# Layer 1 of a two-layer graph kernel: three PSUM banks for expanded Q rows, two groups' sums in one bank, column numbers read from SBUF

## The chip, the cores and the metric

One Trainium2 chip, one NeuronCore. The time is device microseconds of one launch. The kernel before takes 2080.26 us (median of 3 runs, 2078.18 to 2082.84).

## What is computed

A graph of 6,250 nodes of 128 numbers each and 106,250 directed edges sorted by destination passes through two layers, each of the form x = x + layer(relu(layernorm(x))). Layer 0 is a weighted sum over edges. Layer 1, which the change touches, computes one message per edge, chooses its weights by the edge's type (4 types), sums the messages at their destination and runs a GRU cell:

```python
for t in range(n_types):
    h = relu(concat(x[src], x[dst]) @ W1[t] + b1[t])
    m = h @ W2[t] + b2[t]
    msgs += where(edge_type == t, m, 0)
agg = segment_sum(msgs, dst)
...                       # GRU gates of agg and x: r, z, n
return (1 - z) * n + z * x
```

W1 is split in two: P = h @ W1[t][:128] and Q = h @ W1[t][128:] + b1[t] are computed once per node and type, and stored in DRAM (`p_tab`, `q_tab`). An edge's hidden vector is then relu(P[src, t] + Q[dst, t]), and W2 is applied after the sum over edges.

## The kernel before, in words

The edges lie in tiles of 128 (one edge to a partition); 799 tiles are walked in 200 groups of four (`GT`=4). The loops of an edge to its own node are computed apart. Since edges are sorted by destination, two tiles (`PR`=2) touch only a window of 32 nodes, so 32 x 4 types = 128 key columns.

Each engine runs its own instruction list, a loop over steps g, and engines meet only through semaphores. Layer 1's lists are the functions `f1_pool`, `f1_sp`, `f1_dve`, `f1_act`, `f1_pe`. For one group g:

- POOL (`f1_pool`, L2072) issues four indirect DMAs, one per tile, which gather 128 rows of `p_tab`. Their targets form a ring of 12 groups (`R1`) over the tiles G, edge, g_more and rows. Before it refills a slot, POOL waits on `out1`, the count of groups summed.
- SP (`f1_sp`) loads the window's Q rows (`qwin`, four slots) and, for every two groups, the edges' keys as rows (`key_rows`, in the tiles nodew and nodehot).
- DVE makes two one-hot arrays (`hots`): `hot` (L2133, edges on partitions) compares column numbers with each edge's key; `hotT` (L2138, keys on partitions) compares the key rows with the partition's number. In the kernel before, the column numbers are `iota_p`, the first 128 columns of PSUM bank 1, copied there from the SBUF tile `iota` at the start of layer 0 (L1523).
- PE (`expand`, L2244) multiplies the window's Q rows by hotT, which gives each edge its Q row, in PSUM bank 2 or 3.
- DVE (`total`, L2146) adds the gathered P rows to them; ACT (`relu`, L2201) applies relu in place.
- PE (`sums`, L2255) multiplies the result by `hot`, in bank 4 or 5; `out1` counts it. DVE (`add_up`, L2179) adds the two pairs' 128 x 128 sums into `accs`.

The order in a list is written out by hand. In a step g of the kernel before, DVE does total(g+1), hots(g+3), add_up(g-1), then parts of the node update; PE does expand(g+2), sums(g), then parts of the node update; ACT does relu(g+1).

The node update (a GRU) works on chunks of 125 nodes, 50 in all. Chunk c begins at the group `READY1[c]` that can have completed it, and its parts follow at fixed distances in steps: on PE `agg_of` (L2268 to L2270, +1), `gates_of` (L2279 to L2282, +3) and `turned` (L2288, +8); on DVE `candidate` (L2154 and L2155, +5), `blend` (L2159 to L2161, +7) and `add_x` (L2166, +9). The last four values of READY1 are 189, 193, 196 and 200; the last three chunks are 47, 48 and 49. `gates_of(c)` on PE waits for `candidate(c-1)`; `gates(c)` on ACT (L2213, L2214) waits for `gates_of(c)` and for `blend(c-1)`; `agg_of(c)` waits for `gates(c-1)`.

Layer 0 runs ahead of this with lists of its own; its POOL gathers are at L1502, and its DVE list has, in `loop_messages`, a sum of two SBUF tiles over 125 x 512 numbers (L1585), followed by four clamps with a per-partition scale (L1587). PE fills banks 5 and 7 for it with P and Q rows; L1635 adds the bias row to the latter. In layer 0 the column numbers are read from bank 1 too (L1536), and the change leaves that as it is.

Of the kernel before, what the change touches and what calls it, by code (L numbers as in the profile page):

```python
# [17 lines left out]
P = 128  # L18
WIN = 32
GT = 4  # L20
PR = 2
GP = GT // PR
NG = 4
# [8 lines left out]
def gnn_program(nc, x, src, dst, etype, eweight, W0, b0, W1, b1, W2, b2, Wih, Whh, bih, bhh, out):  # L32
    N, D = x.shape
    E = src.shape[0]
    T = W1.shape[0]
    KEYS = WIN * T
# [52 lines left out]
    with ExitStack() as ctx:  # L89
# [22 lines left out]
        HT = 3  # L112
# [5 lines left out]
        key_t = sb("key_t", [P, NT])  # L118
# [23 lines left out]
        iota = sb("iota", [P, KEYS])  # L142
# [61 lines left out]
        NGRP = -(-NTF // GT)  # L204
# [156 lines left out]
        def bcast(ap, n):  # L361
            return ap.unsqueeze(2).to_broadcast([ap.shape[0], ap.shape[1], n])

        def mid(ap, n):
            return ap.unsqueeze(1).to_broadcast([ap.shape[0], n, ap.shape[1]])
# [1687 lines left out]
                loops_stored(p)  # L2053

        PQ_STORED = 16 + 32 * NCH

        def f1_pool(eng):
            eng.wait_ge(s["out0"], NOCT)
# [66 lines left out]
        def f1_dve(eng):  # L2125
            dve_gate_bias(eng)
            for k in ("st_p", "st_q"):
                eng.wait_ge(s[k], PQ_STORED)

            def hots(g):  # L2130
                if g >= NG:
                    eng.wait_ge(s["out1"], g - NG + 1)
                eng.tensor_tensor(hot[:, g % NG], mid(iota_p, GT), bcast(key_t[:, g * GT:(g + 1) * GT], KEYS), ALU.is_equal)  # L2133
                o, half = divmod(g, 2)
                eng.wait_ge(s_k[o % 2], 16 * (o // 2 + 1))
                if g >= HT:
                    eng.wait_ge(s["exp1"], g - HT + 1)
                eng.tensor_scalar(hotT[:, g % HT, :], key_rows[o % 2][:, half * GT * P:(half + 1) * GT * P], part[:, :], None,  # L2138
                                  ALU.is_equal).then_inc(s["hot1"], 1)

            def total(g):
                eng.wait_ge(s["exp1"], g + 1)
                eng.wait_ge(s_g1[g % R1], gathered1(g))
                got = pb[2 + g % 2][:, :].rearrange("p (t d) -> p t d", d=D)
                n = min(GT, NTF - g * GT)
                eng.tensor_tensor(slot1(g % R1)[:, 0:n], got[:, 0:n], slot1(g % R1)[:, 0:n], ALU.add).then_inc(s["sum1"], 1)  # L2146

            d, n_, z, r = gru[:, 4, :], gru[:, 3, :], gru[:, 2, :], gru[:, 1, :]

            def candidate(c):  # L2150
                eng.wait_ge(s["u_rz"], c + 1)
                if c:
                    eng.wait_ge(s["u_out"], c)
                seq(eng, eng.scalar_tensor_tensor(d, pb[7][:, 128:128 + CW], bg[:, 5:6], r, ALU.add, ALU.mult))  # L2154
                eng.tensor_tensor(d, pb[7][:, 0:CW], d, ALU.add).then_inc(s["u_pre"], 1)  # L2155

            def blend(c):
                eng.wait_ge(s["u_tanh"], c + 1)
                seq(eng, eng.tensor_tensor(d, h1b[:, c % 3, :], n_, ALU.subtract))  # L2159
                seq(eng, eng.tensor_tensor(d, d, z, ALU.mult))  # L2160
                eng.tensor_tensor(d, d, n_, ALU.add).then_inc(s["u_new"], 1)  # L2161

            def add_x(c):
                eng.wait_ge(s["u_out"], c + 1)
                eng.wait_ge(s["upd_st"], c * 16 + 16)
                eng.tensor_tensor(o_st[0:CW, :], pb[0][0:CW, 0:D], xs[0:CW, c, 0:D], ALU.add).then_inc(s["u_add"], 1)  # L2166

            def add_up(g):
                if g == 0:
                    eng.wait_ge(s["zeroed"], 2)  # L2170
                    eng.wait_ge(s["c_pe"], NCH)
                if g % NG == 0:
                    base[:] = bases(eng, g * GP, NG * GP)
                eng.wait_ge(s["out1"], g + 1)
                for p in range(GP):
                    if g or p:
                        eng.wait_ge(s["acc1"], g * GP + p)
                    a = accs[:, bass.ds(base[g % NG * GP + p] * T, KEYS)]
                    eng.tensor_tensor(a, pb[4 + g % 2][:, p * KEYS:(p + 1) * KEYS], a, ALU.add).then_inc(s["acc1"], 1)  # L2179

            base = []
            for g in range(-3, STEPS1):
                if 0 <= g + 1 < NGRP:
                    total(g + 1)
                if g + 3 < NGRP:
                    hots(g + 3)
                if 0 <= g - 1 < NGRP:
                    add_up(g - 1)
                if (c := chunk_at(g, U_ADD)) is not None:
                    add_x(c)  # L2190
                if (c := chunk_at(g, U_PRE)) is not None:
                    candidate(c)
                if (c := chunk_at(g, U_NEW)) is not None:
                    blend(c)
# [38 lines left out]
        def f1_pe(eng):  # L2233
            eng.wait_ge(s["acc0"], NOCT)
            for k, n in (("c_h1", NUNIT), ("c_pe", NCH), ("c_qe", NUNIT), ("c_lc", NCH), ("c_la", NUNIT)):
                eng.wait_ge(s[k], n)

            def expand(g):
                eng.wait_ge(s["hot1"], g + 1)
                eng.wait_ge(s_q[g % NG], 16 * GP * (g // NG + 1))  # L2240
                if g >= 2:
                    eng.wait_ge(s["sum1"], g - 1)
                for t in range(min(GT, NTF - g * GT)):
                    ins = eng.matmul(pb[2 + g % 2][:, t * D:(t + 1) * D], hotT[:, g % HT, t * P:(t + 1) * P],  # L2244
                                     qwin[:, g % NG, t // PR, :], start=True, stop=True)
                ins.then_inc(s["exp1"], 1)

            def sums(g):
                eng.wait_ge(s["relu1"], g + 1)
                if g >= 2:  # L2250
                    eng.wait_ge(s["acc1"], (g - 1) * GP)
                last = min(GT, NTF - g * GT) - 1
                for t in range(last + 1):
                    p = t // PR
                    ins = eng.matmul(pb[4 + g % 2][:, p * KEYS:(p + 1) * KEYS], slot1(g % R1)[:, t, :], hot[:, g % NG, t, :],  # L2255
                                     start=t % PR == 0, stop=t % PR == PR - 1 or t == last)
                ins.then_inc(s["out1"], 1)

            agg, d = gru[:, 0, :], gru[:, 4, :]

            def agg_of(c):
                eng.wait_ge(s["acc1"], ready(c) * GP)
                eng.wait_ge(s_ld[c % 3], 48 * (c // 3 + 1))
                if c:
                    eng.wait_ge(s["u_rz"], c)
                keys = accs[:, c * CW * T:(c + 1) * CW * T].rearrange("p (n t) -> p t n", t=T)
                for t in range(T):
                    eng.matmul(pb[6][:, 0:CW], w2[:, t, :], keys[:, t, :], start=(t == 0), stop=False)  # L2268
                eng.matmul(pb[6][:, 0:CW], ident[:, :], a_in[:, c % 2, :], start=False, stop=False)
                eng.matmul(pb[6][:, 0:CW], b2s[:, :], cntb[0:T, c % 2, :], start=False, stop=True).then_inc(s["u_agg"], 1)  # L2270

            def gates_of(c):
                h = h1b[:, c % 3, :]
                eng.wait_ge(s["u_aggc"], c + 1)
                if c:
                    eng.wait_ge(s["u_pre"], c)
                for k in range(2):
                    o = pb[6][:, 128 * (k + 1):128 * (k + 1) + CW]
                    eng.matmul(o, wih[:, k, :], agg, start=True, stop=False)  # L2279
                    eng.matmul(o, whh[:, k, :], h, start=False, stop=True)  # L2280
                eng.matmul(pb[7][:, 0:CW], wih[:, 2, :], agg, start=True, stop=True)
                eng.matmul(pb[7][:, 128:128 + CW], whh[:, 2, :], h, start=True, stop=True).then_inc(s["u_gate"], 1)  # L2282

            def turned(c):
                eng.wait_ge(s["u_new"], c + 1)
                if c:
                    eng.wait_ge(s["u_add"], c)
                eng.transpose(pb[0][0:CW, 0:D], d, ident[:, :]).then_inc(s["u_out"], 1)  # L2288

            for g in range(-2, STEPS1):  # L2290
                if g + 2 < NGRP:
                    expand(g + 2)
                if 0 <= g < NGRP:
                    sums(g)
                if (c := chunk_at(g, U_OUT)) is not None:
                    turned(c)
                if (c := chunk_at(g, U_AGG)) is not None:
                    agg_of(c)
                if (c := chunk_at(g, U_GATE)) is not None:
                    gates_of(c)  # L2300
# [100 lines left out]
```

## Time and profile before

| | |
|---|---|
| median of 3 runs | 2080.26 us |
| the profiled execution | 2078.94 us |
| its span, first to last instruction | 2077.2 us |
| POOL busy | 1540.7 us, 74% |
| PE busy | 1305.3 us, 63% |
| DVE busy | 1028.2 us, 49% |
| ACT busy | 581.0 us, 28% |
| mean granted TensorE clock | 0.802 of full speed |

Busy shares are averages over both layers. POOL's gathers do not move data on POOL: a busy interval there is the time in which it prepares one DMA. In a timeline a row gives the start in us from the start of the span, the length in us, the engine, line, operation, output<-inputs, their shapes and a count; in brackets, the idle time just ahead of it and what ended that.

### The profile page before, as it was taken

To read this page: it belongs to the slowest core of one execution; us is meant where nothing else is said; L and a number is where in the kernel's file an instruction comes from. 1 tells how busy PE (TensorE), PEld (TensorE's weight loads), DVE (VectorE), ACT (ScalarE), POOL (GpSimd) and SP (SyncE) were. 2 spreads that over 40 slices of the span, in tenths; PEclk is the share of its full clock that TensorE was granted. 3 is DMA by queue.
4 is the path that set the end of the run, shared out by engine and by line. 5 is a ranking of instruction groups with operands and counts; after the bars stand their busy time and mean duration, and the time that the engine had idled before them with its cause. 6 is when DMAs were issued, how large, how long until landed. Compare 5 with 4: busy or idle time off the path is not lost.

```text
span 2077.2 us, 25296 instructions
## 1 busy us (share of the span) xinstructions
PE 1305.3 (63%) x7170; PEld 1142.5 (55%) x7170; DVE 1028.2 (49%) x2901; ACT 581.0 (28%) x1541; POOL 1540.7 (74%) x1613
## 2 busy tenths in 40 slices
PE   1245556666655566666666766667676777677676
PEld 0244445545544455444556666666676676666666
DVE  8796344344343343534444455555555554554454
ACT  0644333333333333343431111111111111111111
POOL 6777777777777777777757777777777777777774
PEclk9766776776787777776778888898889878889987
DMA  6412333333333343433344444444444444444442
GB/s 158 120 48 76 81 91 105 84 99 93 85 99 92 85 107 88 109 96 97 102 132 115 118 111 118 113 120 115 112 114 113 115 121 112 114 115 121 116 110 60
DMA packets 192018, 217.15 MB, mean 105 GB/s; under 512 B 66434, under 2 KB 138959, under 8 KB 191373
## 3 DMA queue, kind: packets, MB, share of 16 engines
q0 software_dynamic: 51136, 104.83, 20.5%
q1 hardware_dynamic: 139493, 109.85, 18.8%
q8 instruction: 61, 1.00, 0.2%
q10 hardware_dynamic: 1244, 0.79, 0.2%
q14 instruction: 84, 0.69, 0.1%
HBM read 176.55 MB, written 38.75 MB: 104 GB/s over the span
## 4 chain that ended last, share of the span: by engine, by line
POOL 68%; issue 23%; DVE 5%; ACT 1%; PE 1%; DMA 1%; SPq 0%; DVEq 0%; POOLq 0%; ACTq 0%
POOL accs L1502 32%; POOL G L2072 12%; POOL edge L2072 12%; POOL g_more L2072 6%; POOL rows L2072 6%; ACT accs L1733 1%; DVE accs L782 1%; DVE rows L863 0%; DVE accs L1536 0%; DMA accs<-in_dst_dram 0%; PE bank L1853 0%; DVE G L1547 0%; ACT hot L1733 0%; PE bank L1892 0%; DMA accs<-h_tab,src_t 0%
## 5 line engine op out<-in xcount | busy, mean ns | idle before, releaser
L1502 POOL DMA_INDIRECT accs<-h_tab,src_t x743 | 717.5, 966 | 228.2 <-issue 227.6
L1853 PE MATMUL bank<-accs 128*125 128x138 f32 x1598 | 320.1, 364 | 389.2 <-ACT accs L1722 321.5
L1853 PEld LDWEIGHTS bank<-accs 128*125 128x125 f32 x1598 | 281.4, 253 | 447.6 <-ACT accs L1722 241.8
L2244 PE MATMUL bank<-qwin,hotT 128*128 128x128 f32 x1598 | 275.4, 325 | 288.4 <-DVE hotT L2138 280.3
L2244 PEld LDWEIGHTS bank<-qwin,hotT 128*128 128x128 f32 x1598 | 234.4, 226 | 321.3 <-DVE hotT L2138 309.1
L1722 ACT ACTIVATE accs<-accs,edge 128x128 f32<-128x128 f32 x743 | 236.1, 390 | 517.8 <-DMA accs<-h_tab,src_t 517.6
L2072 POOL DMA_INDIRECT G<-p_tab,src_t x272 | 258.3, 949 | 99.1 <-issue 82.6
L2072 POOL DMA_INDIRECT edge<-p_tab,src_t x271 | 257.5, 950 | 82.6 <-issue 82.0
L1532 DVE COPY accs<-edge 128x16 f32<-128x16 f32 x100 | 20.3, 203 | 361.2 <-PE bank L1853 361.1
L2072 POOL DMA_INDIRECT g_more<-p_tab,src_t x128 | 121.8, 952 | 39.0 <-issue 39.0
L2072 POOL DMA_INDIRECT rows<-p_tab,src_t x128 | 121.2, 947 | 39.0 <-issue 39.0
L2133 DVE TENSOR_TENSOR hot<-bank,key_t 128x512 f32<-128x512 f32 x200 | 136.2, 681 | 1.1 <-DMA q_tab<-hot 1.1
L2179 DVE TENSOR_TENSOR accs<-bank,accs 128x128 f32 x400 | 114.6, 287 | 29.3 <-DVE accs L2179 0.7
L2146 DVE TENSOR_TENSOR G<-bank,G 128x512 f32<-128x512 f32 x68 | 47.0, 691 | 146.9 <-DMA G<-p_tab,src_t 144.6
L2146 DVE TENSOR_TENSOR edge<-bank,edge 128x512 f32<-128x512 f32 x68 | 46.8, 689 | 146.6 <-DMA edge<-p_tab,src_t 145.3
L1536 DVE TENSOR_TENSOR accs<-bank,edge 128x1000 f32<-128x1000 f32 x100 | 118.9, 1189 | 0.0
L2201 ACT ACTIVATE edge<-edge 128x512 f32<-128x512 f32 x68 | 42.8, 630 | 207.2 <-DVE edge L2146 207.1
L2201 ACT ACTIVATE G<-G 128x512 f32<-128x512 f32 x68 | 42.8, 630 | 200.3 <-DVE G L2146 200.2
L2268 PE MATMUL bank<-accs,w 128*128 128x125 f32 x400 | 98.2, 402 | 0.9 <-ACT st L2214 0.8
L2255 PE MATMUL bank<-hot,edge 128*128 128x128 f32 x542 | 90.0, 321 | 3.3 <-ACT edge L2201 2.7
L2255 PE MATMUL bank<-hot,G 128*128 128x128 f32 x544 | 88.0, 315 | 1.6 <-ACT G L2201 1.6
L2255 PEld LDWEIGHTS bank<-hot,edge 128*128 128x128 f32 x542 | 84.3, 237 | 3.6 <-ACT edge L2201 3.6
(240 smaller groups left out, 2234.3 us busy)
## 6 DMA issues: line engine op xcount, KB each, us to landing
qwin<-q_tab SPq DMA_DIRECT2D x400, 64.0 KB
nodew<-key_tab SPq DMA_DIRECT2D x50, 256.0 KB, 3.6
nodehot<-key_tab SPq DMA_DIRECT2D x50, 256.0 KB
accs<-h_tab,src_t POOLq DMA_INDIRECT x743, 2.5
p_tab<-st SPq DMA_DIRECT2D x25, 224.0 KB
q_tab<-st SPq DMA_DIRECT2D x25, 224.0 KB
p_tab<-hot SPq DMA_DIRECT2D x25, 224.0 KB
q_tab<-hot SPq DMA_DIRECT2D x25, 224.0 KB
```

The source lines that it names most:

```text
L1502: eng.indirect_dma_start(slot0(o % R0)[:, t, 0:D], None, table, bass.IndirectOffsetOnAxis(src_t[:, k:k + 1], 0)).then_inc(s_g0[o % R0][t / ...
L1536: eng.tensor_tensor(ones_of(o % HR), mid(iota_p[:, 0:CW], TO), bcast(rel_t[:, cols], CW), ALU.is_equal).then_inc(s["hot0"], 1)
L1722: ins = eng.activation(G0[:, t, 0:D], row, ACT.Copy, scale=w2_t[:, o * TO + t, 0:1])
L1853: ins = eng.matmul(pb[SUM_BANK[o % len(SUM_BANK)]][0:CW, 0:FW], ones_of(o % HR)[:, t, :], slot0(o % R0)[:, t, :], start=t == 0, stop=t == ...
L2072: eng.indirect_dma_start(slot1(g % R1)[:, t, :], None, p_rows, bass.IndirectOffsetOnAxis(src4_t[:, k:k + 1], 0)).then_inc(s_g1[g % R1], 16)
L2133: eng.tensor_tensor(hot[:, g % NG], mid(iota_p, GT), bcast(key_t[:, g * GT:(g + 1) * GT], KEYS), ALU.is_equal)
L2146: eng.tensor_tensor(slot1(g % R1)[:, 0:n], got[:, 0:n], slot1(g % R1)[:, 0:n], ALU.add).then_inc(s["sum1"], 1)
L2179: eng.tensor_tensor(a, pb[4 + g % 2][:, p * KEYS:(p + 1) * KEYS], a, ALU.add).then_inc(s["acc1"], 1)
L2201: eng.activation(slot1(g % R1), slot1(g % R1), ACT.Relu).then_inc(s["relu1"], 1)
L2244: ins = eng.matmul(pb[2 + g % 2][:, t * D:(t + 1) * D], hotT[:, g % HT, t * P:(t + 1) * P], qwin[:, g % NG, t // PR, :], start=True, stop= ...
L2255: ins = eng.matmul(pb[4 + g % 2][:, p * KEYS:(p + 1) * KEYS], slot1(g % R1)[:, t, :], hot[:, g % NG, t, :], start=t % PR == 0, stop=t % PR ...
L2268: eng.matmul(pb[6][:, 0:CW], w2[:, t, :], keys[:, t, :], start=(t == 0), stop=False)
```

## The change

Three edits, all in layer 1. (1) Expanded Q rows rotate over banks 2, 3 and 1 (`EXP_BANK`), and PE expands group g+3 in step g instead of g+2. (2) The sums of groups 2k and 2k+1 lie in the two halves of bank 4 or 5; DVE adds two groups up in every even step (four additions) and none in odd ones. (3) `hot` is compared with `iota` in SBUF, since bank 1 no longer holds the column numbers.

```diff
+        EXP_BANK = (2, 3, 1)
+
+        def expanded(g):
+            return pb[EXP_BANK[g % len(EXP_BANK)]]
+
+        def summed_keys(g, p):
+            return pb[4 + g // 2 % 2][:, (g % 2 * GP + p) * KEYS:(g % 2 * GP + p + 1) * KEYS]
...
-                eng.tensor_tensor(hot[:, g % NG], mid(iota_p, GT), bcast(key_t[:, g * GT:(g + 1) * GT], KEYS), ALU.is_equal)
+                eng.tensor_tensor(hot[:, g % NG], mid(iota[:, :], GT), bcast(key_t[:, g * GT:(g + 1) * GT], KEYS), ALU.is_equal)
...
-                got = pb[2 + g % 2][:, :].rearrange("p (t d) -> p t d", d=D)
+                got = expanded(g)[:, :].rearrange("p (t d) -> p t d", d=D)
...
-                eng.wait_ge(s["out1"], g + 1)
+                eng.wait_ge(s["out1"], 2 * (g // 2) + 2)
...
-                    eng.tensor_tensor(a, pb[4 + g % 2][:, p * KEYS:(p + 1) * KEYS], a, ALU.add).then_inc(s["acc1"], 1)
+                    eng.tensor_tensor(a, summed_keys(g, p), a, ALU.add).then_inc(s["acc1"], 1)
...
-                if 0 <= g - 1 < NGRP:
+                if 0 <= g - 2 < NGRP and g % 2 == 0:
+                    add_up(g - 2)
                     add_up(g - 1)
...
-                if g >= 2:
-                    eng.wait_ge(s["sum1"], g - 1)
+                if g >= len(EXP_BANK):
+                    eng.wait_ge(s["sum1"], g - len(EXP_BANK) + 1)
...
-                if g >= 2:
-                    eng.wait_ge(s["acc1"], (g - 1) * GP)
+                if g >= 4 and g % 2 == 0:
+                    eng.wait_ge(s["acc1"], (g - 2) * GP)
...
-            for g in range(-2, STEPS1):
-                if g + 2 < NGRP:
-                    expand(g + 2)
+            for g in range(-3, STEPS1):
+                if 0 <= g + 3 < NGRP:
+                    expand(g + 3)
```

## Rows read from the trace of the kernel before

**Rows 1.** The chain that ended last, by line, 1051 to 2053.6 us.
```profile
by line: POOL G L2072 25.8%; POOL edge L2072 25.0%; issue 24.2%; POOL g_more L2072 12.1%; POOL rows L2072 12.1%; DMA edge<-p_tab,src_t 0.6%; POOLq L89 0.1%; PE bank L2244 0.1%; PE bank L2255 0.1%; DVE hotT L2138 0.0%; DVE edge L2146 0.0%; D
```

**Rows 2.** Groups on POOL, 1051 to 2054 us: busy us, mean ns, idle before.
```profile
L2072 POOL DMA_INDIRECT G<-p_tab,src_t x272 | 258.3, 949 | 99.1 <-issue 82.6 <-DMA p_tab<-hot 16.5
L2072 POOL DMA_INDIRECT edge<-p_tab,src_t x271 | 257.5, 950 | 82.6 <-issue 82.0 <-PE bank L2255 0.6
L2072 POOL DMA_INDIRECT g_more<-p_tab,src_t x128 | 121.8, 952 | 39.0 <-issue 39.0
```

**Rows 3.** Instructions by line: duration ns min/median/max; first L2072 and L2133 (1060 to 2045 us), then L1585.
```profile
L2072 POOL DMA_INDIRECT G<-p_tab,src_t x266: 940/945/1189, 1059.1 to 2033.8; - x133
...
L2133 DVE TENSOR_TENSOR hot<-bank,key_t x198: 678/680/692, 1073.6 to 2042.7; 128x512 f32<-128x512 f32 x198
...
L1585 DVE TENSOR_TENSOR rows<-hot x25: 691/693/694, 238.8 to 1055.5; 125x512 f32<-125x512 f32 x25
```

**Rows 4.** Timeline in layer 0, around two sums of SBUF tiles (L1585).
```profile
1020.72 0.69 DVE L1585 TENSOR_TENSOR rows<-hot 125x512 f32<-125x512 f32 x1
1020.92 1.32 POOL L1502 DMA_INDIRECT accs<-h_tab,src_t  x1 [0.30 <-issue]
...
1022.27 0.67 DVE L1585 TENSOR_TENSOR rows<-st 125x512 f32<-125x512 f32 x1
1022.54 1.22 POOL L1502 DMA_INDIRECT accs<-h_tab,src_t  x1 [0.30 <-issue]
```

**Rows 5.** Timeline in layer 1: an SBUF difference of 128x125 beside a gather.
```profile
1276.22 0.28 DVE L2159 TENSOR_TENSOR st<-h1b,st 128x125 f32<-128x125 f32 x1
1276.26 1.06 POOL L2072 DMA_INDIRECT g_more<-p_tab,src_t  x1 [0.30 <-issue]
```

**Rows 6.** Timeline in layer 1: `hot` from PSUM beside gathers, three of 106 places.
```profile
1073.62 0.68 DVE L2133 TENSOR_TENSOR hot<-bank,key_t 128x512 f32<-128x512 f32 x1
1074.13 0.94 POOL L2072 DMA_INDIRECT edge<-p_tab,src_t  x1 [0.30 <-issue]
...
1131.06 0.68 DVE L2133 TENSOR_TENSOR hot<-bank,key_t 128x512 f32<-128x512 f32 x1
...
1131.18 0.94 POOL L2072 DMA_INDIRECT G<-p_tab,src_t  x1 [0.30 <-issue]
...
2047.06 0.68 DVE L2133 TENSOR_TENSOR hot<-bank,key_t 128x512 f32<-128x512 f32 x1
...
2047.57 0.94 POOL L2072 DMA_INDIRECT edge<-p_tab,src_t  x1 [0.30 <-issue]
```

**Rows 7.** The group of PE's expansions, 1050 to 2077 us, columns as in Rows 2.
```profile
L2244 PE MATMUL bank<-qwin,hotT 128*128 128x128 f32 x1598 | 275.4, 325 | 288.4 <-DVE hotT L2138 280.3 <-DMA qwin<-q_tab 7.7
```

**Rows 8.** Stretch of 100 us: length, then busy us of PE, PEld, DVE, ACT, POOL.
```profile
1500.00:1600.00 100.00, 69.72 (x445) 65.66 (x445) 51.76 (x130) 18.70 (x40) 75.77 (x80) 0.88 0.44 115
```

**Rows 9.** Timeline of the last microseconds.
```profile
2052.58 0.94 POOL L2072 DMA_INDIRECT edge<-p_tab,src_t  x1 [0.30 <-issue]
...
2056.17 0.56 DVE L2146 TENSOR_TENSOR edge<-bank,edge 128x384 f32<-128x384 f32 x1 [2.59 <-DMA edge<-p_tab,src_t]
2056.65 0.72 DVE L2179 TENSOR_TENSOR accs<-bank,accs 128x128 f32 x2
...
2057.85 0.29 DVE L2155 TENSOR_TENSOR st<-bank,st 128x125 f32<-128x125 f32 x1
...
2058.29 0.46 PE L2279 MATMUL bank<-st,wih 128*128 128x125 f32 x2
...
2060.27 0.29 DVE L2161 TENSOR_TENSOR st<-st 128x125 f32<-128x125 f32 x1
...
2060.91 0.37 ACT L2213 ACTIVATE st<-bank,brz 128x125 f32<-128x125 f32 x1 [2.34 <-PE bank L2282]
...
2061.68 2.10 PE L2268 MATMUL bank<-accs,w 128*128 128x125 f32 x8 [0.49 <-ACT st L2214]
...
2071.45 0.29 DVE L2166 TENSOR_TENSOR st<-bank,xs 125x128 f32<-125x128 f32 x1 [0.47 <-PE bank L2288]
```

More of the change, by code:

```diff
@@ L2240, in expand @@
                 eng.wait_ge(s_q[g % NG], 16 * GP * (g // NG + 1))
-                if g >= 2:
-                    eng.wait_ge(s["sum1"], g - 1)
+                if g >= len(EXP_BANK):
+                    eng.wait_ge(s["sum1"], g - len(EXP_BANK) + 1)
                 for t in range(min(GT, NTF - g * GT)):
-                    ins = eng.matmul(pb[2 + g % 2][:, t * D:(t + 1) * D], hotT[:, g % HT, t * P:(t + 1) * P],
+                    ins = eng.matmul(expanded(g)[:, t * D:(t + 1) * D], hotT[:, g % HT, t * P:(t + 1) * P],
                                      qwin[:, g % NG, t // PR, :], start=True, stop=True)
@@ L2254, in sums @@
                     p = t // PR
-                    ins = eng.matmul(pb[4 + g % 2][:, p * KEYS:(p + 1) * KEYS], slot1(g % R1)[:, t, :], hot[:, g % NG, t, :],
+                    ins = eng.matmul(summed_keys(g, p), slot1(g % R1)[:, t, :], hot[:, g % NG, t, :],
                                      start=t % PR == 0, stop=t % PR == PR - 1 or t == last)
```

## The prediction, made before the changed kernel was run

> **What bounds the kernel now.** I read the busy table first, then the chain of waits for the layer that is changed, then POOL's groups, then single instructions in the timeline. The busy table puts POOL first and no engine near full, which says little over two layers. The chain over 1051 to 2053.6 us is plain: nearly all of it is POOL's gathers and the "issue" gaps between them [rows 1]. The reader is to see that no DVE or PE line has a share above 0.1%. POOL's groups say the same: 799 gathers (the fourth tile's group repeats the third's, 128 at 947 ns), idle 0.30 us ahead of each, and only 0.6 us of idle time laid to PE, that is to a ring slot not yet free [rows 2]. A gather and its gap take 0.944 + 0.305 = 1.249 us; 799 of them are 998 us of the 1002 from the first to the last. So in layer 1 only three things count: how long POOL takes over one gather, whether it ever waits for a slot, and what follows the last gather.
>
> **Edit 1, three banks and expansion one step earlier.** It adds no instruction. It takes a bank wait from PE, but PE's expansions wait for hotT, 280 us in all, and for no bank [rows 7]. What remains binding is hotT of group g+3, which DVE makes after total(g+1). Since sums(g) now stands behind expand(g+3) and no longer behind expand(g+2), it comes one group later, 4 x 1.249 = 5.0 us. ACT's relu and the expansion itself stay where they are, and so do SP's windows, which are released by expansions. POOL would see it through `out1`. Group 199 gets its total at 2056.17 and its sums within 3 us [rows 9]; group 187, twelve groups and 60 us ahead of it, was then summed by 1999, and its slot is refilled from 2050.1 (two gathers before 2052.58). The ring has about 50 us to spare and loses 5: nothing, with 5 us as the price for each place where the cover were gone. PE is busy 70 us of 100, DVE 52 [rows 8], so neither becomes the bound by changing order. Cost taken: 0, bounds -0.6 (the one wait for a slot) and +5.
>
> **Edit 2, two groups per bank.** Again 400 additions, four in even steps, none in odd. Queued behind its wait for `out1` on DVE are the node update's parts and the next total. The wait asks for sums(g-1), issued a step earlier, so it is normally met. PE's agg_of(c), where READY1[c] is odd, now needs additions of its own step; they come right after the hotT for which PE's expand in that step waits anyway, while PE still has eight expansion and eight sum matmuls to do. In the steady part all this lies under POOL: 0. At the end it does not.
>
> The end, by [rows 9]: the last gather starts at 2052.58, its total at 2056.17. DVE then adds one group (0.72 us, two additions), does add_x, and candidate(47) ends at 2058.14, which releases gates_of(48) on PE at 2058.29. After the change step 198 adds two groups there: candidate(47) ends 0.7 to 0.8 us later, and gates_of(48) follows it. Then step 200 adds groups 198 and 199 together. Both versions have by then the same additions behind them, so blend(47), which ended at 2060.56, also ends some 0.8 to 1.0 us later. ACT's gates(48) (2060.91) need both; agg_of(49) (2061.68) needs them; from there to the end nothing changes. I take +1.0 us. The bounds are +0.4 (the two parts overlap with PE's own pieces) and +5: in the last steps PE does each group's sums a step later, beside the parts of chunks 47 and 48, and if it does not catch up by 2057 us the whole 5.0 us of a group stay at the end.
>
> **Edit 3, column numbers from SBUF.** This looks like the least of the three and is the one that I charge for. The comparison's own length hardly moves: 680 ns with one PSUM input, and a sum of two SBUF tiles of 512 columns takes 693 [rows 3]; 200 x 13 ns on DVE are hidden. But `hot` becomes an instruction that reads two SBUF tiles, and these hold up POOL. In [rows 4] the first L1585 runs from 1020.72 to 1021.41, across the start of a gather at 1020.92; that gather takes 1.32 us and not 0.94, and ends 0.82 us after L1585 does. The second ends at 1022.94; its gather ends at 1023.76, again 0.82 later. The 128-column difference of [rows 5] (exact to the ns: -37 to +244 around the start) makes its gather 1.06. A gather of ordinary length ends 0.944 after it starts. So the rule is: a two-SBUF-input instruction that starts before a gather (at least some 37 ns) and is still running 0.127 us (0.944 - 0.817) into it makes that gather longer by its own end minus the gather's start minus 0.127. One that starts inside a gather costs nothing. Applied to all 50 L1585, the rule finds 28 collisions and 7.12 us; the records show 7.13 us. The same geometry with `hot` from PSUM costs nothing now: [rows 6] shows the first, a large and the last of 106 such places, all with gathers of 0.94.
>
> The Trainium skill ("SBUF — State Buffer", section "SBUF: two separate sides") says that DVE and GpSimd share a port pair as an exclusive lock, which a DVE instruction with two SBUF inputs also takes, though only against a GpSimd instruction that reads SBUF. The rows agree, collision by collision: were the rule read so that preparing a DMA is no such reading, edit 3 would cost nothing, and the sum would be +1.
>
> Now the price. Put a `hot` of 0.69 us in the place of each of the 200 present ones. 106 start at least 0.037 us ahead of a gather and reach more than 0.127 us into it: the first costs 1073.62 + 0.69 - 1074.13 - 0.13 = 0.06 us, the one at 1131.06 costs 0.44, the last 0.06. Their sum is 17.7 us, 0.167 each, and since POOL is the chain, it moves the end one for one. A delay does not heal itself: total(g+1), and with it hot, starts when the last gather of its group lands, so its distance to POOL's next gathers stays what it was. The DVE delays by POOL in the other direction (an L1585 begins late when a gather is reading) are under DVE's cover. If starts fell evenly over POOL's period, the window of 0.56 - 0.04 = 0.52 us out of 1.249 would catch 42%, at 0.26 each: 22 us. If only starts 0.08 or more ahead counted, where all records agree, it were 13.7. Edit 2 shifts phases a little in both directions, since even steps are longer on DVE; replaying POOL's period with totals drawn from the present distances gives 12 to 20 for these cases. The outer bounds are 0 (no collision) and 200 x 0.56 = 112 us (every one at its worst). I take 17.5.
>
> **Sum.** 2078.94 of the profiled execution + 17.5 + 1.0 = 2097.4. The profiled execution lies 1.3 us under the median of the runs; against that median the same sum gives 2098.8. I forecast 2098.5 us.
>
> **Rivals.**
>
> A. No collision (ends not slower). The mechanism is that `iota` is one row of 128 numbers, read four times over, and key_t is read with a stride of 0, so that the second input may not occupy what L1585's does; or that it is the sum and not a comparison that collides. Against it: the difference L2159 collides at 128 columns too, so neither operation nor size is special. It decides if no gather beside a `hot` is above 0.96 us. Time: 2080.3 + 1.0 = 2081.
>
> B. The phases move onto the collision. `hot` starts most often 0.6 to 0.9 us after a gather's start (101 of 200), and the costly starts lie at 0.69 to 1.21. A shift of all landings by 0.3 us would put most of them there, with 0.3 us each: 2080 + 60 at the worst, about 2118 for half. For it: when a gather is lengthened its own data leave later. Against it: totals spread over a microsecond and more, so a common shift is unlikely.
>
> C. Faster. Present collisions of hotT and of blend cost POOL 799 x 0.0057 = 4.5 us (the mean of 950 over 944 in rows 2); pairing the additions moves blend and could spare some, and A would have to hold as well. Time: 2080.3 + 1 - 4.5 = 2077, and at best the edge of a measurable gain.
>
> D. The order of PE tells in the tail, +5 in place of +1. It rides on the forecast and gives 2103.
>
> **How the numbers follow.** The forecast with D in it has 0.79, A 0.12, B 0.06, C 0.03. The forecast's own range is +10 to +27: 2090 to 2107. To hold the time 8 times in 10 it needs some room on both sides, for lucky phases below and part of B above, and A is left out: 2086 to 2110. What can be told from no change is 0.2%, 4.2 us. Faster by more than that: 0.03. Within it: 0.12, which is A. Slower: 0.85.
>
> **What would show it.** Right: the mean of a layer-1 gather rises from 950 to some 970 ns, with maxima near 1.46 us and each long gather ending 0.82 us after a `hot`; about half of the `hot`s do so; the last gather starts some 17 us later while layer 0 keeps its time; L2133 stays near 0.69; from the last gather's start to the end of the span, 24.6 us now, it is about a microsecond more. Wrong: gathers at 950 with the end unmoved (A); idle time on POOL laid to L2255 (edit 1's cover gone); long gathers that end with no `hot`.

## The result: 21 us slower

The changed kernel takes 2102.37 us (median of 6 runs, 2099.34 to 2104.56) against 2081.25 us for the kernel before (6 runs, 2078.18 to 2082.84). The ratio is 1.0102, 95% interval 1.0089 to 1.0115: slower by 1.0%, some 21 us. The forecast was 2098.5 us, 18.2 over the median then shown; the measured time lies 3.9 us above it and inside its range of 2090 to 2107. Its profiled execution takes 2100.48 us, its span is 2098.7 us, 21.5 more than before.

The busy table and POOL's layer-1 groups of the changed kernel (busy us, mean ns, idle before), which answer to [rows 2]:

```profile
PE 1302.1 (62%) x7170; PEld 1137.3 (54%) x7170; DVE 1040.4 (50%) x2901; ACT 575.7 (27%) x1541; POOL 1561.2 (74%) x1613
...
L2079 POOL DMA_INDIRECT edge<-p_tab,src_t x271 | 265.8, 981 | 82.6 <-issue 82.3 <-PE bank L2263 0.3
L2079 POOL DMA_INDIRECT G<-p_tab,src_t x272 | 264.3, 972 | 99.2 <-issue 82.6 <-DMA p_tab<-hot 16.6
L2079 POOL DMA_INDIRECT g_more<-p_tab,src_t x128 | 125.6, 981 | 39.0 <-issue 39.0
L2079 POOL DMA_INDIRECT rows<-p_tab,src_t x128 | 124.5, 972 | 39.0 <-issue 39.0
```

The four groups were 758.8 us busy and are 780.2, 21.4 more, with the same number of gathers and the same idle time. The ring is not the reason: idle time laid to PE fell from 0.6 to 0.3 us. POOL simply takes longer over some gathers, 976 ns in the mean and not 950. The layer's first gather starts at 1050.83 us (before 1051.53), the last at 2073.22 (before 2052.58); the end follows 25.4 us after that (before 24.6). Gathers and what follows them make the whole difference: 21.4 - 0.7 + 0.8.

What a lengthened gather looks like, in the timeline of the changed kernel (start us, length us), answering to [rows 6]; then the minimum, median and maximum in ns of two gather groups and of `hot`:

```profile
1569.12 0.68 DVE L2140 TENSOR_TENSOR hot<-iota,key_t 128x512 f32<-128x512 f32 x1
1569.17 1.45 POOL L2079 DMA_INDIRECT edge<-p_tab,src_t  x1 [0.30 <-issue]
...
L2079 POOL DMA_INDIRECT edge<-p_tab,src_t x262: 940/945/1449, 1070.8 to 2061.5; - x131
L2079 POOL DMA_INDIRECT g_more<-p_tab,src_t x128: 940/945/1448, 1091.8 to 2023.4; - x128
...
L2140 DVE TENSOR_TENSOR hot<-iota,key_t x197: 680/681/754, 1072.6 to 2057.2; 128x512 f32<-128x512 f32 x197
```

`hot` ends at 1569.80, the gather at 1570.62, 0.82 us later. The median gather is untouched at 945; the maximum went from 1189 to 1449. `hot` itself is as short as before. So a view that lists DVE's costs shows nothing of this edit, and the price stands in another engine's rows.

Each gather over 955 ns can be laid to the DVE instruction after whose end it ends, by 0.817 us (an instruction that was running beside the gather's start) or by 0.118 us (see the last section). Times over 944 ns, summed over the 799 gathers of layer 1:

| us (gathers) | hot | hotT | blend | all |
|---|---|---|---|---|
| kernel before | 0 | 3.53 (33) | 0.85 (16) | 4.5 |
| changed | 20.24 (90) | 5.46 (36) | 0.01 (1) | 25.9 |

### The profile page after: what moved, and what is told of

Same layout as the page of the kernel before. It is cut to its first block, busy times and chain, and to the rows that moved or that the text cites. A ratio compares the mean times of both kernels' runs of the same rounds, so it can differ in the third digit from the quotient of the medians.

```text
span 2098.7 us, 25196 instructions
## 1 busy us (share of the span) xinstructions
PE 1302.1 (62%) x7170; PEld 1137.3 (54%) x7170; DVE 1040.4 (50%) x2901; ACT 575.7 (27%) x1541; POOL 1561.2 (74%) x1613
## 4 chain that ended last, share of the span: by engine, by line
POOL 71%; issue 23%; DVE 2%; ACT 1%; DMA 1%; PE 1%; SPq 0%; DVEq 0%; POOLq 0%; ACTq 0%
POOL accs L1502 34%; POOL G L2079 13%; POOL edge L2079 12%; POOL g_more L2079 6%; POOL rows L2079 6%; ACT accs L1733 1%; DVE rows L863 0%; DMA accs<-in_dst_dram 0%; ACT accs L1710 0%; DMA edge<-p_tab,src_t 0%; ACT hot L1733 0%; DMA accs<-h_tab,src_t 0%; PE bank L1892 0%; DMA h_tab<-h1b 0%; DMA h_tab<-nodew 0%
## 5 line engine op out<-in xcount | busy, mean ns | idle before, releaser
L2252 PE MATMUL bank<-qwin,hotT 128*128 128x128 f32 x1598 | 264.7, 316 | 319.5 <-DVE hotT L2145 311.6
L2252 PEld LDWEIGHTS bank<-qwin,hotT 128*128 128x128 f32 x1598 | 222.7, 216 | 353.0 <-DVE hotT L2145 341.8
L2079 POOL DMA_INDIRECT G<-p_tab,src_t x272 | 264.3, 972 | 99.2 <-issue 82.6
L2079 POOL DMA_INDIRECT edge<-p_tab,src_t x271 | 265.8, 981 | 82.6 <-issue 82.3
L2140 DVE TENSOR_TENSOR hot<-iota,key_t 128x512 f32<-128x512 f32 x200 | 137.1, 685 | 41.3 <-PE bank L2263 40.2
L1536 DVE TENSOR_TENSOR accs<-bank,edge 128x1000 f32<-128x1000 f32 x100 | 118.9, 1189 | 0.0
L2221 ACT ACTIVATE st<-bank,brz 128x125 f32<-128x125 f32 x50 | 18.3, 367 | 253.4 <-PE bank L2290 227.1
L2276 PEld LDWEIGHTS bank<-accs,w 128*128 128x128 f32 x400 | 81.2, 230 | 4.0 <-issue 0.6
L2263 PEld LDWEIGHTS bank<-hot,G 128*128 128x128 f32 x544 | 82.4, 232 | 0.0
```

The source lines that it names most:

```text
L1536: eng.tensor_tensor(ones_of(o % HR), mid(iota_p[:, 0:CW], TO), bcast(rel_t[:, cols], CW), ALU.is_equal).then_inc(s["hot0"], 1)
L2079: eng.indirect_dma_start(slot1(g % R1)[:, t, :], None, p_rows, bass.IndirectOffsetOnAxis(src4_t[:, k:k + 1], 0)).then_inc(s_g1[g % R1], 16)
L2140: eng.tensor_tensor(hot[:, g % NG], mid(iota[:, :], GT), bcast(key_t[:, g * GT:(g + 1) * GT], KEYS), ALU.is_equal)
L2252: ins = eng.matmul(expanded(g)[:, t * D:(t + 1) * D], hotT[:, g % HT, t * P:(t + 1) * P], qwin[:, g % NG, t // PR, :], start=True, stop=True)
L2263: ins = eng.matmul(summed_keys(g, p), slot1(g % R1)[:, t, :], hot[:, g % NG, t, :], start=t % PR == 0, stop=t % PR == PR - 1 or t == last)
```

## The experiments

Each ratio is to executions of the kernel before on the same chip, taken together with the run. The runs fall into three such sets, in which the kernel before had medians of 2078.28, 2083.03 and 2083.84 us, so medians of different sets are not set side by side. "Excess" is the sum of the table above.

**Edit 3 alone.** The kernel before with one line changed.

```diff
-                eng.tensor_tensor(hot[:, g % NG], mid(iota_p, GT), ...
+                eng.tensor_tensor(hot[:, g % NG], mid(iota[:, :], GT), ...
```

> The kernel before with edit 3 alone: hot is compared with the column numbers in SBUF. Collision theory: the 106 places counted in the trace of before cost 17.7 us, so 2081.3 + 17.7 = 2099, gathers at 972 ns mean, tail unchanged at 24.6 us. If the changed kernel's extra 3 to 4 us come from phases that edit 1 moved, this run is 3 to 4 us faster than the changed kernel; if they come from feedback of the collisions on themselves, it is as slow as it, near 2101 to 2102. Rival (orders, not SBUF): 2081.

Measured: 2098.83 us, ratio 1.0099 (1.0081 to 1.0116). POOL's groups:

```profile
L2072 POOL DMA_INDIRECT edge<-p_tab,src_t x271 | 265.1, 978 | 82.6 <-issue 82.3 <-PE bank L2255 0.3
L2072 POOL DMA_INDIRECT G<-p_tab,src_t x272 | 262.6, 965 | 99.4 <-issue 82.6 <-DMA p_tab<-hot 16.8
L2072 POOL DMA_INDIRECT rows<-p_tab,src_t x128 | 125.0, 977 | 39.0 <-issue 39.0
L2072 POOL DMA_INDIRECT g_more<-p_tab,src_t x128 | 124.0, 969 | 39.0 <-issue 39.0
```

One edit of one operand gives nearly all of the slowdown. The mean is 972 ns as expected, the excess 22.5 us, of which `hot` has 19.5 in 108 gathers (expected 17.7 in 106) and hotT 2.8. The span is 17.7 us longer than before.

**Edits 1 and 2 without edit 3.** Bank 1 is needed for the column numbers, so PE's new order runs with two expansion banks.

```diff
-        EXP_BANK = (2, 3, 1)
+        EXP_BANK = (2, 3)
...
-                eng.tensor_tensor(hot[:, g % NG], mid(iota[:, :], GT), ...
+                eng.tensor_tensor(hot[:, g % NG], mid(iota_p, GT), ...
```

> The changed kernel with PE's new order and the paired additions kept, but the column numbers read from PSUM bank 1 again, so that expansions rotate over banks 2 and 3 only (expand(g+3) waits for hotT of g+3 anyway, which comes after the total that frees its bank). Collision theory: the hot line lengthens no gather; layer-1 excess falls from 25.9 us to 4.5 to 6.5 us, and the time lies within 0.2% of the kernel before, about 1 to 3 us over it (tail +0.8). Rival (order and pairing cost the time): about 20 us over the kernel before.

Measured: ratio 1.0021 (1.0012 to 1.0031), about 4 us, excess 6.8 us: none by `hot`, 6.8 by hotT in 56 gathers. Two of POOL's four groups (busy, mean ns, idle before):

```profile
L2079 POOL DMA_INDIRECT G<-p_tab,src_t x272 | 259.1, 952 | 99.2 <-issue 82.6 <-DMA p_tab<-hot 16.6
L2079 POOL DMA_INDIRECT edge<-p_tab,src_t x271 | 257.9, 952 | 82.6 <-issue 82.3 <-PE bank L2263 0.3
```

The large rival, that the new orders cost the 20 us, is out. But the cost is more than the 1 us that I gave these edits. The third bank together with column numbers in PSUM has no time on record: all eight banks are in use in layer 1, and the version written for it, with the columns in a free part of bank 0, leaves DVE's reads and PE's writes of that bank unordered. So what the third bank does by itself stays open.

**Edit 2 alone, and PE's order alone.** The first is the kernel above with PE's loop back at `expand(g + 2)`, the second the kernel before with this:

```diff
-            for g in range(-2, STEPS1):
-                if g + 2 < NGRP:
-                    expand(g + 2)
+            for g in range(-3, STEPS1):
+                if 0 <= g + 3 < NGRP:
+                    expand(g + 3)
```

> Edit 2 alone: paired sums and additions, PE's old order, column numbers in PSUM. Theory: the tail from the last gather's start is 25.4 us as in the changed kernel instead of 24.6 (so the extra 0.8 us is the pairing's), hot waits for no sums, gathers as in the kernel before; within 0.1% of it. Rival (the tail's 0.8 us come from sums a step later): tail 24.6 us here.

> PE's new order alone (expand(g+3) ahead of sums(g)), two expansion banks, column numbers in PSUM, additions as before. Theory: the 40 us that hot waits for sums in the changed kernel appear here, with no time lost: gathers within 1 us of before in sum, tail 24.6 us, within 0.1% of the kernel before. Rival: the wait shows on the chain, 2 us or more over it.

Measured: pairs alone 1.0011 (1.0003 to 1.0020), excess 7.6 us, of it hotT 5.8; order alone 1.0002 (0.9993 to 1.0010), excess 6.3 us, of it hotT 5.2. What `hot` waits for on DVE, in the order alone, in the changed kernel, and nothing in the pairs alone (groups on DVE; busy, mean ns, idle before and its end):

```profile
L2133 DVE TENSOR_TENSOR hot<-bank,key_t 128x512 f32<-128x512 f32 x199 | 136.0, 683 | 44.2 <-PE bank L2255 43.8
```

```profile
L2140 DVE TENSOR_TENSOR hot<-iota,key_t 128x512 f32<-128x512 f32 x200 | 137.1, 685 | 41.3 <-PE bank L2263 40.2
```

```profile
L2140 DVE TENSOR_TENSOR hot<-bank,key_t 128x512 f32<-128x512 f32 x199 | 135.5, 681 | 0.1
```

So a wait of 44 us in sum is new with PE's order, and no loss of time can be measured beside it. The pairing costs about 2 us, 0.6 to 4.2 by its interval. Which rows make these 2 us is not shown: hotT's collisions are nearly the same in the order alone, 5.2 us, where no time is lost. I had expected gathers in both as in the kernel before (4.5); both missed, by 2 to 3 us. (In the pairs alone 1.5 us of the excess are not collisions: its ordinary gathers have a median of 947 ns and not 944. In the runs that split L1585 or hotT, further on, this part is 1.1 to 1.5 us.)

On the tail the sums do not decide. From the last gather's start to the end it is 26.0 us with pairs and 22.6 with the order, but runs whose tail is that of the kernel before range over 24.2 to 25.7 (seven profiles, that of the kernel before among them). The granted TensorE clock differs there. In the first 8 us after the last gather's start it is 1.00 of full speed (2.4 GHz throughout) in the order alone, in the kernel with both splits (the last experiment), with two banks and in the changed kernel, and 0.67 to 0.89 in the other seven of the eleven profiles (0.88 in the kernel before). The four at 1.00 can be compared. Here are gates_of(48) in the order alone (last gather at 2056.43) and with two banks (last gather at 2052.95):

```profile
2061.88 0.46 PE L2279 MATMUL bank<-st,wih 128*128 128x125 f32 x2
2059.71 0.46 PE L2287 MATMUL bank<-st,wih 128*128 128x125 f32 x2 [1.22 <-DVE st L2162]
```

It begins 5.45 us after the last gather's start in both kernels without pairing, and 6.76 and 6.77 us after it in both with pairing; agg_of(49) begins after 8.58 us twice and after 9.89 and 9.90. At an equal clock the pairing costs 1.3 us on this path, and PE's order nothing.

**The same bytes in four pieces.** Edit 3 alone, with `hot` made by four instructions of 128 columns.

```diff
-                eng.tensor_tensor(hot[:, g % NG], mid(iota[:, :], GT), bcast(key_t[:, g * GT:(g + 1) * GT], KEYS), ALU.is_equal)
+                for t in range(GT):
+                    eng.tensor_tensor(hot[:, g % NG, t, :], iota[:, :],
+                                      key_t[:, g * GT + t:g * GT + t + 1].to_broadcast([P, KEYS]), ALU.is_equal)
```

> The kernel before with edit 3, but hot made by four instructions of 128 columns each instead of one of 512. The same bytes are read from the same places. Collision theory: only a piece's end counts, so of 0.28 us pieces some 90 to 100 span a gather's start and cost 0.06 us each: 5 to 6 us in all, 2086 to 2088 us. Rival (bandwidth: the cost goes with the bytes that DVE reads from SBUF beside POOL): as e2_sbuf_only, 2099.

Measured: ratio 1.0050 (1.0037 to 1.0064), 10 us and not 20. The pieces of `hot` cost 6.6 us (76 gathers), near the 5 to 6 expected, so the cost does not go with the bytes. The rest was not expected: the four take 0.2 us more than the one, hotT starts later by this, and its own collisions rose from 3.5 us in the kernel before to some 10 us. So the time came out at 2090.47 us, above the 2086 to 2088 expected.

**The phase moved on purpose.** Edit 3 alone, with `hot` issued after hotT. Nothing is added or taken away.

```diff
-                eng.tensor_tensor(hot[:, g % NG], mid(iota[:, :], GT), ...
                 ...
                 eng.tensor_scalar(hotT[:, g % HT, :], ...
+                eng.tensor_tensor(hot[:, g % NG], mid(iota[:, :], GT), ....then_inc(s["hot1"], 1)
```

> The kernel before with edit 3 and with hotT made ahead of hot, so that hot starts 0.4 us later after its total. The instructions are the same. Collision theory with fixed landings: moving all 200 starts by 0.4 us in the trace of before raises the sum from 17.7 to 42 us, so about 2120 us (2112 to 2124, some of it given back by feedback). Rival (a cost per byte or per instruction, whatever the phase): as e2_sbuf_only, 2099.

Measured: 2128.49 us, ratio 1.0230 (1.0215 to 1.0245), 48 us over the kernel before. Two costly places of its timeline:

```profile
1509.34 0.48 DVE L2137 TENSOR_SCALAR hotT<-nodehot,part 128x512 f32<-128x512 bf16 x1
1509.73 0.68 DVE L2139 TENSOR_TENSOR hot<-iota,key_t 128x512 f32<-128x512 f32 x1
1509.86 1.38 POOL L2072 DMA_INDIRECT G<-p_tab,src_t  x1 [0.30 <-issue]
...
1513.96 0.68 DVE L2139 TENSOR_TENSOR hot<-iota,key_t 128x512 f32<-128x512 f32 x1
1514.04 1.42 POOL L2072 DMA_INDIRECT G<-p_tab,src_t  x1 [0.30 <-issue]
```

Moving a start by 0.4 us more than doubles the cost, 48.5 us in 117 gathers. The fixed landings of the kernel before had given 42; the measured time lies above the expected range, and nothing was given back. That the collisions themselves moved later starts onto gathers would explain the other 6 us, but is not shown. The rival, a cost by instruction or by byte, is out.

**The rule used to gain, in layer 0.** The kernel before, its sum L1585 in four pieces.

```diff
-                    seq(eng, eng.tensor_tensor(m_rows[:, k, :], p_st(c), q_st(c), ALU.add))
+                    for t in range(T):
+                        ins = eng.tensor_tensor(m_rows[:, k, t * D:(t + 1) * D], p_st(c)[:, t * D:(t + 1) * D],
+                                                q_st(c)[:, t * D:(t + 1) * D], ALU.add)
+                    seq(eng, ins)
```

> The kernel before with one thing changed in layer 0: the sum of two SBUF tiles of 125x512 (L1585) is made by four instructions of 128 columns. In the kernel before its 50 instances lengthen 28 gathers by 7.1 us in all. Collision theory: the pieces' ends by the same rule give 20 to 24 collisions and 1.7 to 1.8 us, so layer 1 starts 5 us earlier and the time is 5 us less (ratio 0.9975). Rival (layer 0's gathers are not its bound where these sums run, or the cost goes with bytes): no difference.

Measured: ratio 0.9987 (0.9977 to 0.9997), some 3 us less and not 5. Its four pieces, and the gather beside them (1.03 us where [rows 4] has 1.32):

```profile
1024.14 0.90 DVE L1586 TENSOR_TENSOR rows<-hot 125x128 f32<-125x128 f32 x4
1024.23 1.03 POOL L1502 DMA_INDIRECT accs<-h_tab,src_t  x1 [0.30 <-issue]
```

The sum now costs 2.5 us (22 gathers) in place of 7.1, but the clamps behind it 1.4 in place of 0.2, since they too start later. 3.4 us are left, near the 3 us timed (0.6 to 4.8 by the interval). The profiled execution itself does not show the gain: its layer 1 begins at 1054.53 us, and not earlier than the 1051.53 of the kernel before. Near the start of layer 0, beside DVE's COPY_PREDICATED instructions of 1.4 us each, this execution has a gather of 4.83 us and one of 3.45, where the kernel before has one of 3.45. In the eleven profiles the start of layer 1 ranges from 1049.6 to 1056.0 us, so the gain rests on the timed executions and on the sum of collisions.

**The rule used on hotT, and both together.**

```diff
-                eng.tensor_scalar(hotT[:, g % HT, :], key_rows[o % 2][:, half * GT * P:(half + 1) * GT * P], part[:, :], None,
-                                  ALU.is_equal).then_inc(s["hot1"], 1)
+                for t in range(GT):
+                    ins = eng.tensor_scalar(hotT[:, g % HT, t * P:(t + 1) * P],
+                                            key_rows[o % 2][:, (half * GT + t) * P:(half * GT + t + 1) * P], part[:, :], None,
+                                            ALU.is_equal)
+                ins.then_inc(s["hot1"], 1)
```

> The kernel before with hotT (0.48 us, one SBUF input, its output in SBUF) made by four instructions of 128 columns. In the kernel before hotT lengthens 33 gathers by 3.5 us: by its read beside a gather's start (ends 0.82 us after it) and by running on at 0.83 us into one. Collision theory: pieces of 0.28 us are too short for the second kind and nearly so for the first; layer-1 excess falls from 4.5 to about 2 us, and the time by 2 to 3 us (ratio 0.999). Rival (more DVE work a group, expansions 0.4 us later, costs something on the chain): slower than before.

> Both splits on the kernel before: L1585 in layer 0 and hotT in layer 1. Collision theory: the two gains add, 3 to 4 us in layer 0 and 2 to 3 us in layer 1, ratio 0.997. Rival: the gains of e4_split_layer0_sum were chance, ratio 1.000.

Measured: hotT alone 0.9986 (0.9974 to 0.9997), excess 3.2 us (2 expected; 1.1 of the 3.2 lie in ordinary gathers); both together 0.9971 (0.9960 to 0.9983), 6 us less than the kernel before. POOL's groups and hotT's, in the kernel with both:

```profile
L2075 POOL DMA_INDIRECT G<-p_tab,src_t x272 | 257.8, 948 | 99.2 <-issue 82.4 <-DMA p_tab<-hot 16.6 <-PE bank L2261 0.3
L2075 POOL DMA_INDIRECT edge<-p_tab,src_t x271 | 257.2, 949 | 82.6 <-issue 82.6
...
L2142 DVE TENSOR_SCALAR hotT<-nodehot,part 128x128 f32<-128x128 bf16 x400 | 91.0, 306 | 0.0
```

DVE spends nearly twice as long on hotT (182 us, before 99) and the kernel is faster: DVE has room and POOL has none. This version beats both kernels.

## Why the prediction was right, and where it was off

*The bound.* Right. Layer 1 is still POOL's gathers end to end.

*Edit 3, the rule and its price.* The mechanism is as predicted: a gather ends 0.82 us after the `hot` that spans its start, and 90 gathers were hit (106 counted). The term was mis-sized: 17.5 us predicted, 20.2 measured in the changed kernel and 19.5 alone. The rule is not what was off. Applied to the changed kernel's own start times it gives 20.3 us, and to the two runs with edit 3 alone (in either order of hot and hotT) 19.4 and 47.9 where their records show 19.5 and 48.5. What was off is the assumption that the starts keep the distances of the trace of before. They did not, and the shifts were not neutral. The collisions themselves and the new wait of `hot` can both shift them; their shares were not separated.

*Edit 1, cost nothing because only POOL's ring sees later sums.* The time is right (1.0002 for the order alone), in part by luck, and the reason was incomplete. `out1` is waited for in a second place, by `hots` on DVE, whose ring of `hot` has four slots; there the later sums cost 40.2 us of waiting in 37 places. I listed the wait's readers by their price on POOL and missed DVE. The wait stays off the chain, but the order comes with 5.2 us of hotT's collisions and not 3.5. In the profile of the order alone the excess is 1.8 us more than before and the tail 2.0 us shorter at its higher granted clock, so the zero is the sum of parts and not the absence of them.

*Edit 2, nothing in the steady part.* This step failed. I put its shifts of phase at nothing. The pairs alone are about 2 us slower in the timed runs, and in the profile hotT's collisions go from 3.5 to 5.8 us (in the changed kernel they are 5.5). Part of the 2 us can be the tail; how they divide stays open.

*The tail, +1.0.* Measured +0.8. The timeline of the changed kernel, answering to [rows 9]:

```profile
2073.22 0.94 POOL L2079 DMA_INDIRECT edge<-p_tab,src_t  x1 [0.30 <-issue]
...
2077.40 0.72 DVE L2186 TENSOR_TENSOR accs<-bank,accs 128x128 f32 x2 [0.29 <-issue]
2078.34 0.73 DVE L2186 TENSOR_TENSOR accs<-bank,accs 128x128 f32 x2 [0.21 <-DVE accs L2186]
...
2079.55 0.29 DVE L2162 TENSOR_TENSOR st<-bank,st 128x125 f32<-128x125 f32 x1
...
2079.99 0.46 PE L2287 MATMUL bank<-st,wih 128*128 128x125 f32 x2 [1.22 <-DVE st L2162]
...
2081.97 0.29 DVE L2168 TENSOR_TENSOR st<-st 128x125 f32<-128x125 f32 x1
...
2083.12 2.00 PE L2276 MATMUL bank<-accs,w 128*128 128x125 f32 x8 [0.43 <-ACT st L2222]
```

Counted from the last gather's start: gates_of(48) begins at 6.77 us (5.71 before), with 1.22 us of PE waiting for candidate(47) that was not there before; blend(47) ends at 9.04 (7.98 before); agg_of(49) begins at 9.90 (9.10 before). The path is the one forecast. That the cost is the pairing's is shown by the four profiles with a clock of 1.00 over these microseconds: 1.3 us with pairs, none with the order. The kernel before ran this stretch at 0.88 and the changed kernel at 1.00, so the 0.8 us between their two profiles hide part of it, and +1.0 lay so near partly by luck.

*The rivals.* A is out: all broadcast forms collide. B, phases drifting onto the collision, did not happen by itself but is real, as the run with `hot` after hotT shows at 48 us. (B's figure of 2118 for half does not follow from its 60 us at the worst, half of which gives 2110.) C and D did not occur.

*The whole.* +21.5 us of span is +20.2 from `hot`, +1.9 from hotT, -0.8 from blend, +0.8 in the tail and -0.7 that layer 0 was shorter in this execution. The forecast had no term for hotT and blend.

## What to carry to other kernels

When POOL's DMA preparation is the chain, look at every DVE instruction with two SBUF inputs or with one SBUF input and an SBUF output, and count how often it is running as a gather begins; here PSUM as one input made it free, and cutting it into pieces of 0.28 us made it cheaper (`hot` from 19.5 to 6.6 us, L1585 from 7.1 to 2.5), even at more DVE time. Count the instructions behind the pieces too, since they start later. Price such a collision by the phases, and remember that any edit on DVE moves them. When a producer is moved later, look for every reader of its semaphore, not only the one on the critical engine.

## What the runs showed of the hardware

A gather on POOL meets DVE at two points. The first is 0.127 us after its start (0.944 - 0.817): an instruction with two SBUF inputs that started ahead of the gather and is still running then delays the gather's end to its own end + 0.817 us. An undivided `hot` that started 35 ns ahead did so, one that started 31 ns ahead did not. hotT (one SBUF input, output in SBUF) does so too, in 22 of its 33 gathers in the kernel before, but had to start earlier: with `hot` read from PSUM and hotT in one piece, no start less than 89 ns ahead of the gather delayed it. The second point was met in layer 1 by hotT: it delayed the end to hotT's end + 0.118 us, when hotT still ran 0.83 us into the gather. With `hot` from PSUM this took a start at most 0.469 us into the gather, and starts from 0.473 us on cost nothing; behind the four pieces of `hot` some that began 0.48 to 0.57 us into it did so as well, so that limit is not a fixed one. Neither L1585 nor the two-SBUF `hot` met the second point. The Trainium skill ("SBUF — State Buffer", section "A bandwidth-pool intuition that's wrong (but worth ruling out)") states "blocked until DVE-end + ~115 ns" for a DMA beside a copy; the second point's 118 ns agree with it, the first point's 817 ns do not. The page's rule that a DVE instruction holds the pair for its whole length (same page, "SBUF: two separate sides") agrees with both points in that the gather waits for the instruction's end; but one with two SBUF inputs that starts inside a gather costs that gather nothing, as `hot` often did. So the delay is not the overlap's length: it is DVE's end minus a fixed point in the gather.
